# A fused two-layer kernel: the first batch's field split over two slots, and one rotation placed ahead of a gate product

**Profiler page.** How to read it: one execution, slowest core, us unless ns; L and a number is a source line. 1 busy time by engine, 2 the same in 40 slices (tenths; PEclk the granted TensorE clock), 3 DMA queues, 4 the chain that set the end, 5 groups by cost and what they waited for, 6 DMA issues and landing times.

```text
span 2488.4 us, 54483 instructions
## 1 busy us (share of the span) xinstructions
PE 2356.3 (95%) x18880; PEld 2094.2 (84%) x18880; DVE 1849.6 (74%) x5116; ACT 1253.7 (50%) x3771; POOL 1019.8 (41%) x1074
## 2 busy tenths in 40 slices
PE   4899999999987799999999999899999999999999
PEld 3687878878866688888888887799999999999999
DVE  6777777777777766666666665568877888888876
ACT  2656665666654355455455455334325555555522
POOL 4645546455443544544544545123322222222063
PEclk7999999999998899999999999899999999999999
DMA  4311211212120222122122122121116677777443
GB/s 120 109 43 46 58 46 47 47 46 59 35 86 9 65 53 55 42 50 55 41 52 54 42 53 64 47 69 39 40 41 219 227 238 230 241 228 235 154 119 124
DMA packets 153079, 225.71 MB, mean 91 GB/s; under 512 B 54294, under 2 KB 123174, under 8 KB 142054
## 3 DMA queue, kind: packets, MB, share of 16 engines
q1 hardware_dynamic: 143942, 203.56, 28.1%
q0 software_dynamic: 8864, 18.66, 2.9%
HBM read 159.32 MB, written 27.16 MB: 75 GB/s over the span
## 4 chain that ended last, share of the span: by engine, by line
PE 71%; DVE 10%; issue 8%; ACT 7%; POOL 2%; DMA 1%; SPq 0%; POOLq 0%; ACTq 0%; DVEq 0%
PE bank L55 55%; PE bank L136 7%; PE bank L1250 2%; PE bank L339 2%; ACT P L1446 2%; PE bank L366 1%; PE bank L1291 1%; ACT Ph L621 1%; DVE xe L884 1%; ACT PTh L633 1%; ACT L1494 1%; POOL P L1723 1%; DVE Ph L770 1%; DVE xe L887 1%; DVE sgs L908 1%
## 5 line engine op out<-in xcount | busy, mean ns | idle before, releaser
L1446 ACT ACTIVATE P<-P,mx 128x144 f32<-128x144 f32 x512 | 206.4, 404 | 347.5 <-DVE mx L1556 347.5
L55 PE MATMUL bank<-xD_hi,w1e_lo 128*128 128x256 f32 x880 | 251.8, 286 | 0.0
L2549 POOL DMA_INDIRECT xE<-d_y,ixs x78 | 111.7, 1433 | 339.6 <-PE bank L136 312.0
L55 PE MATMUL bank<-w2e_hi,hrD_hi 128*128 128x256 f32 x880 | 249.0, 283 | 0.0
L55 PE MATMUL bank<-w2e_lo,hrD_hi 128*128 128x256 f32 x880 | 248.9, 283 | 0.0
L55 PE MATMUL bank<-w2e_hi,hrD_lo 128*128 128x256 f32 x880 | 248.9, 283 | 0.0
L1076 POOL TENSOR_TENSOR xe<-xe 128x704 f32<-128x704 f32 (+3 forms) x64 | 88.3, 1380 | 388.3 <-DVE xe L889 388.0
L55 PE MATMUL bank<-xD_lo,w1e_hi 128*128 128x256 f32 x880 | 246.6, 280 | 0.0
L55 PE MATMUL bank<-xD_hi,w1e_hi 128*128 128x256 f32 x880 | 246.3, 280 | 0.0
L2158 ACT ACTIVATE hD<-bank,b1E 128x256 f32<-128x256 f32 x312 | 126.9, 473 | 197.3 <-PE bank L55 183.2
L1723 POOL TENSOR_TENSOR P<-P,rs 128x512 f32<-128x512 f32 x128 | 133.1, 1040 | 182.2 <-DVE rs L1565 177.4
(11 more groups left out here) (318 smaller groups left out, 7813.6 us busy)
## 6 DMA issues: line engine op xcount, KB each, us to landing
w1raw<-in_ew SPq DMA_DIRECT2D x39, 1024.0 KB, 6.0
w2raw<-in_ew SPq DMA_DIRECT2D x39, 1024.0 KB, 4.9
K<-Kn SPq DMA_DIRECT2D x256, 72.0 KB, 2.1
Q<-Qn SPq DMA_DIRECT2D x256, 64.0 KB, 2.0
d_ys<-oE SPq DMA_DIRECT2D x39, 256.0 KB, 2.4
d_rot<-QK SPq DMA_DIRECT2D x16, 512.0 KB, 2.9
Rs<-d_rot SPq DMA_DIRECT2D x64, 128.0 KB, 4.2
b2E<-in_eb SPq DMA_DIRECT2D x39, 128.0 KB, 3.4
```

Source lines behind the costliest of these rows:

```text
L55: inst = e.matmul(out, l, r, start=k == 0, stop=k == len(pairs) - 1)
L1446: inst = e.activation(P1[t % 2][:, n, :], P1[t % 2][:, n, :], ACT.Exp, bias=mx1[t % 2][:, 2 * g + sg:2 * g + sg + 1], scale=-1.0, accum_ou ...
L2549: e.indirect_dma_start(out=xE[q % 2][c], out_offset=None, in_=d_y, in_offset=bass.IndirectOffsetOnAxis(ap=ixs[r % 4][:, c:c + 1].bitcast(U ...
```

**Old kernel.**

- measured time, median of 3: 2487.05 us (2486.1 to 2489.55)
- the profiled execution's own time: 2490.11 us
- its span: 2488.4 us, 54483 instructions
- mean granted TensorE clock: 0.977 of full speed
- TensorE busy: 2356.3 us, 95%
- VectorE busy: 1849.6 us, 74%
- ScalarE busy: 1253.7 us, 50%
- GpSimd busy: 1019.8 us, 41%
- chain that ended last: TensorE 71%, VectorE 10%, issue 8%, ScalarE 7%

**Reference program.**

```python
# layer 0, end
x = x + L0_attn(...)                                   # category and FFN follow
h = silu(fp4_linear(c, w_gate)) * fp4_linear(c, w_up)  # c = x @ W[cat] + b[cat]
x = x + fp4_linear(h, w_down)
# layer 1, start: the field
lap_x = yp_x[:, :, :-2] - 2.0 * y + yp_x[:, :, 2:]
lap_y = yp_y[:, :-2, :] - 2.0 * y + yp_y[:, 2:, :]
f = zX * lap_x + zY * lap_y + zR * y * (1.0 - y)
# layer 1, attention
n = f * rsqrt(mean(f * f) + eps) * g_norm
q, k, v = split(n @ W_qkv)
q = q * cos + rotate_half(q) * sin                     # k likewise
```

**Change tried.** Two things move on VectorE, and one on ScalarE; no operation is added or taken away.

- The function `field` is cut in two. Its first two operations stay; the last two, which add the terms up, become `field_sum`. For batch 0 `field_sum` runs one slot later (after `add_attention(14)` and ahead of the maxima that follow), and so does the square of the field on ScalarE. For all other batches the two run back to back as before.
- The generator yields once more, right after the second rotation `rotate(0, 1)` of the second attention. The loop runs that piece in round 16, slot 6, ahead of `gated(15, 0, 0)`, which waits for the tanh of the gate product. Before, it stood in round 17, slot 0, behind the quantization steps of the last hidden tile.

```diff
                     if p == 5:
                         add_ffn(b - 2)
+                    if b == B and p == 6:
+                        run(following, 1)
                     if p == 6:
                         gated(b - 1, 0, 0)
                         gated(b - 1, 0, 1)
...
-                    if b == -3 and s == 2:
+                    if b == -3 and s == 3:
                         square(0)
...
             def field(b):
                 if not 0 <= b < B:
                     return
-                y, zX, zY = X[:, b], zs[:, 0, b:b + 1], zs[:, 1, b:b + 1]
+                y = X[:, b]
                 e.wait_ge(s_v, vs.n)
                 e.tensor_tensor(fa, fa, y, ALU.mult).then_inc(*vs.up())
                 e.scalar_tensor_tensor(out=fu, in0=y, scalar=-2.0, in1=fu, op0=ALU.mult, op1=ALU.add).then_inc(*vs.up())
+
+            def field_sum(b):
+
+                if not 0 <= b < B:
+                    return
+                zX, zY = zs[:, 0, b:b + 1], zs[:, 1, b:b + 1]
                 e.wait_ge(s_v, vs.n)
                 e.scalar_tensor_tensor(out=fa, in0=fu, scalar=zY, in1=fa, op0=ALU.mult, op1=ALU.add).then_inc(*vs.up())
...
                     if b == -3 and s == 1:
                         field(0)
+                    if b == -3 and s == 2:
+                        field_sum(0)
...
                     if s == 1:
                         rotate(b + 1, 1)
+                    if b == -1 and s == 1:
+                        yield
...
                     if s == 1:
                         field(entering(b))
+                        field_sum(entering(b))
```

**Effect.** The edit hardly moved the run time (-0.2%).

| | before | after |
|---|---|---|
| median time, 22 executions each | 2487.84 us | 2482.69 us |
| ratio (95% interval) | | 0.998 (0.9973 to 0.9987) |
| the profiled execution: own time, span | 2490.11, 2488.4 us | 2488.70, 2486.9 us |

The change made the kernel about 5 us faster (2487.84 x 0.002; 3.2 to 6.7 us by the interval). Single executions spread over 2484.5 to 2494.0 us before and 2477.7 to 2491.2 us after, so the two spans, 1.5 us apart, don't show the gain; stretches cut between the same two instructions do.

What follows compares the result with a forecast made beforehand. TensorE is busy 95% of the span, but at both places it idles and the chain of waits runs through VectorE. 2.4 us (field) and 1.2 us (rotation) sum to 3.6 us: 2487.05 - 3.6 = 2483.4 us, range 2480.3 to 2486.6.

Steps and rivals of the forecast that it cites:

- Step one: Round 15: two field operations of batch 0 move behind the maxima TensorE waits for, which start 2.4 us earlier; 2.4 us gained.
- Step two: Rounds 15 and 17: TensorE's clock may add or take about 2 us; a shorter round 15 gap may leave less lower-level work.
- Step three: Round 17: the second rotation, 1.2 us, fits into VectorE's 2.42 us wait ahead of the gate; batch 1's field comes 1.2 us earlier.
- The rival: Last down product and projections beside it: clock stays low, 8.5 us in all, 2495.5 us; chance of slower by over 0.2% 0.04.

**Why the prediction came out right in its total, and wrong in two of its terms.**

The prediction was 2483.4 us, in a range of 2480.3 to 2486.6 us; measured were 2482.69 us. It summed 2.4 us for the field and 1.2 us for the rotation, and left about 2 us either way to the clock. It was counted from 2487.05 us, the first three executions of the kernel before; over 22 these have a median of 2487.84 us. So 3.6 us were forecast and about 5 us came, and 0.8 us of the closeness of the two times is luck.

**The main cause.** The gain comes from the split of the first batch's field, in round 15. With the split alone the kernel was 3.7 us faster (ratio 0.9985, 0.9974 to 0.9997), with the rotation alone it was as fast as before (1.0003, 0.9994 to 1.0012). From the maxima of slot 1 (VectorE's row maxima of the attention scores) to the addition of the FFN of batch 13, three profiles with the old field took 28.42, 27.97 and 28.06 us, and three with the split field 23.53, 23.50 and 23.55 us: 4.6 us less in the mean. Up to the start of the second attention the difference is 4.6 us as well (118.12 and 113.56 us in the mean), so in these profiles what was gained in round 15 arrives, and it is in line with the whole time (5.0 us, 3.2 to 6.7, and 5.2 us, 2.7 to 7.7, in two comparisons of the full change).

**Step one, the field on VectorE: right.** TensorE had stood 4.38 us (2.77 and 2.71 us in two other profiles) waiting for these maxima, which came behind the whole field. Taking two operations out from ahead of them was to bring 2.4 us. It brought 2.56 us (10.67 to 8.11 us between the two sets of maxima), in every profile with the split. That the two operations would cost nothing in their new place was nearly right: they delay the next maxima, and 0.4 us come back as a wait of TensorE for ScalarE's copy.

**Step two, the clock: left open, and in the profiles it is half of the gain.** The prediction named a shorter gap in round 15 as a way to less work at the lower level of TensorE's clock, but put nothing of it into the sum. In the stretch from these maxima to VectorE's addition of the category's bias TensorE's scores, two groups of turns and category product took 7.5 us before (1.10, 1.51, 1.49 and 3.41) and 4.5 us after (0.92, 0.89, 0.82 and 1.89), and the stretch fell from 9.08 to 6.36 us; turns are transpositions by a product with the identity. That isn't the luck of one trace: with the gap left in place it was 9.08, 8.62 and 8.71 us at a granted clock of 0.60 to 0.62, and with the split field 6.36, 6.35 and 6.36 us at 0.97 to 1.00. The granted clock of whole executions points the same way: its median was 0.978 in the full change (8 executions) and 0.976 in the split alone (8), against 0.975 before (29) and 0.974 in the rotation alone (11), all timed together; but with 22 useless matmuls in the gap it was 0.978 too (12), in a kernel that was no faster.

The size of this term could have been read off beforehand: the wait and the category product stood in the trace, 426 ns a matmul there (3.41 / 8) against 236 ns for the output projection of the same shape at full clock (1.89 / 8). That the excess would go with a shorter gap could only be supposed. ScalarE's square of the field moved as well, out of this stretch, but it isn't the reason: with the square in its old place and the gap filled the stretch was 6.36 us too.

That the idle gap lowers the clock is shown in the profiles, but not in the whole time. With TensorE idle for 4.38, 2.77 and 2.71 us ahead of the scores the work behind ran at the lower level; with 1.81, 0.14 and 0.14 us idle (the split field) it ran at the full one. With useless matmuls in the gap and nothing else changed, the stretch ran at 1.00 in both kernels that were profiled, and took 6.36 us where the filling (3.09 us) put the scores off by only 0.14 us. This fits what the Trainium skill says in "TensorE: Matmul & The Clock Gate", section "What's actually happening": "the default state is throttled, and activity releases the throttle". Yet these two kernels were as fast as before on the average (0.9994, 0.9984 to 1.0005, and 1.0006, 0.9997 to 1.0015). In the first the filling took 5.07 us and delayed the scores by 2.15 us, so little was left to gain. In the second, which should have gained over 2 us, the profile was of its fastest execution, with a mean granted clock of 0.982 where the ten others had 0.973 to 0.977. An estimate from the rows of this second kernel: 26 added records of 115 ns take 3.0 us, and at the lower level about 6 us, more than the gap of 2.7 to 4.4 us, so that in some executions they delay what they should speed up. No profile of such an execution was taken; this stays open.

**Step three, the rotation: mis-sized, 0.5 us for 1.2 us.** In the whole time the rotation alone showed no gain at all, though 0.5 us is below what its interval (1.5 us faster to 3 us slower) can tell. In the profiles it fits into the wait for the gate, as forecast (that wait fell from 2.42 to 1.15 us), and the third projection left TensorE's 7.09 us gap, which as forecast wasn't won by that: gaps of 3.51 and 5.60 us stood in its place. But the field of batch 1, which TensorE waits for next, ended only 0.5 us earlier behind the quantization (5.30 us instead of 5.81 us, three profiles each). The rotation's two operations had read PSUM and run beside GpSimd's first rounding operation, 0.60 us from one to the next. Without them the field's operations, which read SBUF twice, meet both of GpSimd's long ones: one fell from 1.25 to 0.68 us, but another rose from 0.75 to 2.03 us; from the first to the last of them it is 4.86 us instead of 4.17 us, which takes 0.7 of the 1.2 us back. The step that failed was to take 1.2 us of work off VectorE and let the rest keep its durations.

This agrees with the Trainium skill's "SBUF — State Buffer", section "SBUF: two separate sides": VectorE operations with two SBUF inputs and GpSimd operations that read SBUF exclude each other for the whole instruction. The trace of the changed kernel agrees roughly: GpSimd's operation ran from 819.59 to 821.59 us, and VectorE's, begun at 820.09 us, ended at 822.12 us, 0.53 us behind it.

**The rival, a clock that stays low: it didn't come.** The prediction's way to slower was a lower clock over the 36 matmuls of the last down product and the projections beside them. In all eight profiles these 36 start 122 to 125 ns apart, the full level. The fourth projection took 2.93 to 2.95 us, at the lower level, in all six profiles without useless matmuls, with the rotation moved or not.

So the total was right for a reason that was only half in it, and partly by luck: 2.56 us about as forecast, 0.5 us instead of 1.2 us, some 2.3 to 2.7 us from the clock that had no term, and 0.4 us given back. The forecast of a change within 0.2% stands at its border: the ratio is 0.998.

**What to carry to other kernels.**

Where TensorE waits some microseconds for another engine, look at the durations of the matmuls behind the gap as well: if they run at the lower level, shortening the gap can be worth the wait and their excess together, in the profiles here 2.56 us and 2.3 to 2.7 us more. When an operation is moved away on VectorE, write down what will then stand beside GpSimd's operations; here an operation that read PSUM took the same time there (0.68 us for the rotation's, 0.75 us for the field's last) as beside an idle GpSimd, while one with two SBUF inputs went from 0.75 to 2.03 us. With single executions that spread by 10 us, compare stretches between the same instructions in several profiles, and don't take the mechanism of one profile for the mean of the times: here the kernel with 13 useless matmuls in the gap was 9.5 us faster in its profiled execution (2480.50 us) than in its median (2489.98 us).

**What was not expected of the hardware.**

- The lower level also fell on TensorE's output projection ahead of the maxima in round 15 (3.05 us instead of 1.89 us in the changed kernel), in some profiles and not in others, with the same instructions before it. Where this work isn't waited for it costs nothing: with the split field it was 3.05 us in one profile and 1.89 us in another, and the maxima stood 8.11 us apart in both.
- One VectorE operation, the third of the field of batch 1, took 0.75 us with GpSimd idle and 2.03 to 2.04 us beside GpSimd's rounding, each in at least three profiles.
